# Order of the head of a macaron block: norms, router choices, weight maxima and splits

## The diff under test

The norm of block r + 2 now stands ahead of the choice of block r, with the finding of places of block r - 1 between its statistics and its normalisation; the transposed rows alternate between two buffers (`xnt` and `xnt_r`). GpSimd's power and scatter are ordered to match. All 24 maxima, the scales and all 24 splits come after the last choice and the tables. The first two x tiles of the FFN are normalised and split after 16 low halves on VectorE and 18 high halves on ScalarE. TensorE's and ScalarE's loops over blocks are written out. The token numbers are copied once for all blocks. Two waits of TensorE ahead of the attention's projections go.

```diff
--- before.py
+++ after.py
@@ -53,8 +53,8 @@
 WMIN = 1e-12
 EXPONENT = 0x7F800000
 SCALE_STEPS = 8
-LOOK = (4, 5)
-SPLIT = (6, 7)
+ROUTE_AHEAD = 2
+START_AT = 18
 OPEN = 1
 NORM_STEPS, ROUTE_STEPS, TABLE_STEPS = 3, 21, 18
 CONSTS = 6 + 2 * G + 3 + 3
@@ -252,6 +252,7 @@
                                                             sem("w_low"), sem("w_saved"))
         gu_done, silu_done, h_ready = sem("gu_done"), sem("silu_done"), sem("h_ready")
         h_high, h_split = sem("h_high"), sem("h_split")
+        max_found = sem("max_found")
         h_turned = [sem("h_turned0"), sem("h_turned1")]
         turn_open = sem("turn_open")
         d_done, y_ready, y_scattered, y_free = sem("d_done"), sem("y_ready"), sem("y_scattered"), sem("y_free")
@@ -369,13 +370,6 @@
 
             return 2 if k >= NGU else k % 2
 
-        def beside(r):
-
-            of = LOOK if r in LOOK else SPLIT
-            n = NMAT // len(of)
-            k = of.index(r) * n
-            return range(k, k + n // 3), range(k + n // 3, k + n)
-
         block = ctx.enter_context(nc.Block())
 
 
@@ -631,12 +625,13 @@
 
 
             pool.sem_inc(y_free, OPEN)
-            power(0, ln_t[:, 5, :], rows_in(0, tiles)[:, :, C_RSTD], 0)
-
-            for r in range(B):
-                if r < B - 1:
-                    power(r + 1, ln_t[:, 5, :], rows_in(r + 1, tiles)[:, :, C_RSTD], r + 1)
-                scatter(r, r, rows_in(r, tiles), r, scattered[0])
+            for r in range(ROUTE_AHEAD):
+                power(r, ln_t[:, 5, :], rows_in(r, tiles)[:, :, C_RSTD], r)
+            for r in range(B + 1):
+                if r + ROUTE_AHEAD < B:
+                    power(r + ROUTE_AHEAD, ln_t[:, 5, :], rows_in(r + ROUTE_AHEAD, tiles)[:, :, C_RSTD], r + ROUTE_AHEAD)
+                if r:
+                    scatter(r - 1, r - 1, rows_in(r - 1, tiles), r - 1, scattered[0])
             scatter_pads(0)
             pool.wait_ge(ratio_ready, 1)
             pool.tensor_tensor(qk_ratio[:, 1:2], qk_ratio[:, 0:1], mhalf[:, 0:1], ALU.pow).then_inc(root_ready, 1)
@@ -843,9 +838,17 @@
                     silu(j, 1, type(j) is int and j == 0)
                     high_h(j, 1)
 
+                if n == 0:
+                    for k in range(START_AT):
+                        high(k)
+                    high_x(0)
+                    high_x(1)
+                    for k in range(START_AT, NMAT):
+                        high(k)
                 nc.scalar.preload_act_table(ACT.Silu)
-                high_x(0)
-                high_x(1)
+                if n:
+                    high_x(0)
+                    high_x(1)
                 step(0, 0)
                 step(1, 1)
                 tile_loop(act, step)
@@ -854,20 +857,15 @@
 
 
             nc.scalar.preload_act_table(ACT.Exp)
-            copy_xnt(0)
-            with act.Fori(0, SPLIT[0]) as r:
-                exp_logits(r, bank[2])
-                copy_xnt(r + 1)
+            turned = (xnt, xnt_r)
+            copy_xnt(0, turned[0])
+            exp_logits(0, bank[2])
+            copy_xnt(1, turned[1])
+            for r in range(B - 1):
+                if r + ROUTE_AHEAD < B:
+                    copy_xnt(r + ROUTE_AHEAD, turned[r % 2])
+                exp_logits(r + 1, bank[2])
             act.wait_ge(scales_ready, 1)
-            for r in SPLIT:
-                now, later = beside(r)
-                for k in now:
-                    high(k)
-                exp_logits(r, bank[2])
-                if r < B - 1:
-                    copy_xnt(r + 1)
-                for k in later:
-                    high(k)
             ffn(0)
 
 
@@ -986,10 +984,12 @@
                 nc.tensor.matmul(rk[:, 0:TB * G], ones[:], seen[:, 0:TB].rearrange("p t g -> p (t g)"),
                                  start=False, stop=True).then_inc(rank_done, 1)
 
-            def ffn(n, tot):
+            def totals(tot):
+
+                nc.tensor.matmul(tot[:, 0:G], ones[:], seen[:, TB], start=True, stop=True).then_inc(totals_done, 1)
+
+            def ffn(n):
                 t0 = n * NS
-
-                nc.tensor.matmul(tot[:, 0:G], ones[:], seen[:, TB], start=True, stop=True).then_inc(totals_done, 1)
 
                 def parts(chunks):
 
@@ -1050,28 +1050,27 @@
 
             pe.wait_ge(const_made, CONSTS)
             pe.wait_ge(wr_loaded, 16 * (1 + G))
+            turned = (xnt, xnt_r)
             turn_batch(0)
-            with pe.Fori(0, SPLIT[0]) as r:
-                logits(r, r, bank[2])
-                turn_batch(r + 1)
+            logits(0, 0, bank[2], turned[0])
+            turn_batch(1)
+            for r in range(B):
+                if r + ROUTE_AHEAD < B:
+                    pe.wait_ge(xnt_ready, (r + ROUTE_AHEAD) * DC)
+                    turn_batch(r + ROUTE_AHEAD)
                 rank(r, bank[3])
+                if r < B - 1:
+                    logits(r + 1, r + 1, bank[2], turned[(r + 1) % 2])
+            totals(bank[2])
 
             pe.wait_ge(wmax_found, 1)
             nc.tensor.transpose(bank[4][0:NSPAN, 0:P], wm[:], ident[:]).then_inc(wmax_turned, 1)
             pe.wait_ge(wmax_diag, 1)
             nc.tensor.matmul(bank[5][:, 0:NSPAN], ones[0:NSPAN, :], wmt[:, 1:NSPAN + 1], start=True, stop=True).then_inc(wmax_spread, 1)
-            with pe.Fori(SPLIT[0], B - 1) as r:
-                logits(r, r, bank[2])
-                turn_batch(r + 1)
-                rank(r, bank[3])
-            logits(B - 1, B - 1, bank[2])
-            rank(B - 1, bank[3])
-            ffn(0, bank[2])
-
-
-
-            pe.wait_ge(aw_loaded, 16 * ATTN_LOADS)
-            pe.wait_ge(apads_made, 3)
+            ffn(0)
+
+
+
             pe.wait_ge(qk_scaled, 2)
 
             def project(m, w, chunks=range(DC)):
@@ -1244,7 +1243,8 @@
             turn_batch(route_use(B - 1))
             logits(2 * B - 1, route_use(B - 1), bank[7], xnt_r)
             rank(2 * B - 1, bank[6])
-            ffn(1, bank[7])
+            totals(bank[7])
+            ffn(1)
 
 
         @block.vector
@@ -1460,11 +1460,17 @@
                         finish(j - 2)
                     low_h(j, 1)
 
+                if n == 0:
+                    for k in range(START_AT - AHEAD):
+                        low(k)
                 norm_tile(0)
                 low_x(0)
                 expert_weights(0)
                 norm_tile(1)
                 low_x(1)
+                if n == 0:
+                    for k in range(START_AT - AHEAD, NMAT):
+                        low(k)
                 step(0, 0)
                 step(1, 1)
                 tile_loop(dve, step)
@@ -1475,16 +1481,13 @@
 
 
             dve.wait_ge(const_made, CONSTS)
-            dve.wait_ge(x_loaded[0], 16)
-            whole(stats_route(0, rows_in(0, tiles), rows_in(0, tiles_i), 0))
-            norm_route(0, rows_in(0, tiles))
-
             def largest(k):
-                nc.vector.tensor_reduce(wmax[:, k:k + 1], w32(k), AX.X, ALU.max, apply_absolute_value=True)
+                nc.vector.tensor_reduce(wmax[:, k:k + 1], w32(k), AX.X, ALU.max, apply_absolute_value=True).then_inc(max_found, 1)
 
             def scales():
 
                 step = Chain(dve, scale_step, 0)
+                dve.wait_ge(max_found, NMAT)
                 nc.vector.tensor_reduce(wm[:, 0:2], wmax[:, 0:NGU].rearrange("p (e w) -> p w e", w=2), AX.X, ALU.max)
                 nc.vector.tensor_reduce(wm[:, 2:3], wmax[:, NGU:NMAT], AX.X, ALU.max)
                 dve.wait_ge(qk_loaded, 16 * QK_LOADS)
@@ -1517,38 +1520,28 @@
                 nc.vector.scalar_tensor_tensor(out=w_part(k, 1), in0=w32(k), scalar=w_scale[:, i:i + 1],
                                                in1=w_part(k, 0), op0=ALU.mult, op1=ALU.subtract).then_inc(w_low, 1)
 
-            def route(r, x_count, between=None):
-
-                now, later = beside(r) if between else ((), ())
-                for k in now:
-                    between(k)
-                more = type(r) is not int or r < B - 1
-                if more:
-                    dve.wait_ge(*x_count)
-                    whole(stats_route(r + 1, rows_in(r + 1, tiles), rows_in(r + 1, tiles_i), (r + 1) * TB))
-                    norm_route(r + 1, rows_in(r + 1, tiles))
-                step = whole(choose(r, rows_in(r, tiles)))
-                if not more:
-
-                    find_place(r, r, bank[3], step)
-                    tables(0, bank[2])
-                for k in later:
-                    between(k)
-                if more:
-                    find_place(r, r, bank[3], step)
-
-            def came(r):
-
-                return x_loaded[r % 2], 16 * (r // 2 + 1)
-
-            for r in range(LOOK[0]):
-                route(r, came(r + 1))
+            def stats_rows(r):
+                dve.wait_ge(x_loaded[r % 2], 16 * (r // 2 + 1))
+                whole(norm_stats(r, rows_in(r, tiles), rows_in(r, tiles)[:, :, C_MEAN]))
+
+            nc.vector.tensor_copy(tiles_i[:, 0:NT, C_TOK], token_no[:])
```

(19 more changed lines are left out.)

## The computation

```python
x = hidden_states                                   # (8, 512, 256)
x = x + 0.5 * ffn(layernorm(x), macro_w, micro_w, gate_w, up_w, down_w)
x = x + attn(layernorm(x), Wq, bq, ..., pos_bias)   # windows of 128, stride 64
x = x + 0.5 * ffn(layernorm(x), ...)

def ffn(x, ...):                                    # 4096 tokens, 4 groups of 2 experts
    macro = sigmoid(xf @ macro_w)                   # 4 group scores, the best one is taken
    micro = sigmoid(einsum("td,gde->tge", xf, micro_w))     # both experts of the group
    w = (macro_full[:, :, None] * micro_full).reshape(T, 8)
    h = silu(einsum("td,edf->tef", xf, gate_w)) * einsum("td,edf->tef", xf, up_w)
    return einsum("te,tef,efd->td", w, h, down_w)
```

## Baseline

| | us |
|---|---|
| median of 3 runs (lowest, highest) | 1353.22 (1348.62, 1354.01) |
| the profiled execution's own time | 1357.0 |
| its span in the profile | 1355.3 |
| busy over the span: PE, DVE, ACT, POOL | 1094.5, 897.5, 670.0, 346.2 |
| busy in 60 to 90 us: PE, DVE, ACT, POOL | 9.73, 27.51, 1.59, 8.73 |
| busy in 120 to 150 us: PE, DVE, ACT, POOL | 7.85, 26.76, 17.13, 6.21 |
| first FFN matmul starts at | 168.98 |

### One profiled run, no edit

How to read it: one execution, slowest core, us unless ns; L and a number is a source line. 1 busy time by engine, 2 the same in 40 slices (tenths; PEclk the granted TensorE clock), 3 DMA queues, 4 the chain that set the end, 5 groups by cost and what they waited for, 6 DMA issues and landing times.

```text
span 1355.3 us, 30430 instructions
## 1 busy us (share of the span) xinstructions
PE 1094.5 (81%) x7627; PEld 704.3 (52%) x7628; DVE 897.5 (66%) x3515; ACT 670.0 (49%) x2354; POOL 346.2 (26%) x576
## 2 busy tenths in 40 slices
PE   4423099999999349998999989898853699999995
PEld 3422045556656225566666566666533366566653
DVE  5688855555555529898888889888944455555551
ACT  1004433333333128988878888788840233333331
POOL 3411401111111402325352625343442011111111
PEclk9999999999999679898989899998975899999997
DMA  8810157776555341440413132322007355555562
GB/s 271 304 39 16 55 120 187 184 177 151 116 118 114 109 101 38 112 101 20 133 50 101 59 92 70 81 91 61 33 32 279 79 123 115 117 122 115 117 118 47
DMA packets 249940, 148.00 MB, mean 109 GB/s; under 512 B 194736, under 2 KB 228656, under 8 KB 249072
## 3 DMA queue, kind: packets, MB, share of 16 engines
q1 hardware_dynamic: 243024, 128.04, 38.5%
q0 software_dynamic: 6816, 18.81, 4.4%
HBM read 58.26 MB, written 36.36 MB: 70 GB/s over the span
## 4 chain that ended last, share of the span: by engine, by line
PE 63%; DVE 8%; issue 5%; POOL 4%; DMA 4%; ACT 4%; SPq 1%; DVEq 0%; POOLq 0%; ACTq 0%
PE bank L1005 25%; PE bank L1015 13%; PE bank L963 6%; PE bank L1080 5%; PE bank L1142 4%; ACT w_all L929 3%; PE bank L1115 3%; PE bank L1102 3%; DVE w_all L1592 2%; PE bank L1153 2%; PE bank L977 1%; DVE w_all L1611 1%; DVE xa L1285 1%; DVE w_all L1517 1%; POOL sorted_rows L608 1%
## 5 line engine op out<-in xcount | busy, mean ns | idle before, releaser
L1005 PE MATMUL bank<-w_all,ctxt 128*128 x1680 | 388.4, 382 | 47.4 <-DMA ctxt<-ctxt 45.8
L929 ACT ACTIVATE w_all<-w_all 128x128 f32<-128x128 f32 x896 | 348.2, 391 | 100.0 <-DVE w_all L1592 97.8
L1005 PEld LDWEIGHTS bank<-w_all,ctxt 128*128 128x128 f16 x1680 | 165.2, 98 | 222.2 <-issue 55.9
L1592 DVE CUSTOM_DVE_ANT_0 w_all<-bank,w_all 128x128 f32<-128x128 f32 x896 | 205.7, 286 | 71.5 <-PE bank L1115 65.1
L1426 DVE SCALAR_TENSOR_TENSOR hb<-bank,ew,sl 128x512 f32<-128x512 f32 x140 | 105.1, 751 | 192.1 <-ACT sl L824 191.8
L1015 PE MATMUL bank<-w_all,qs 128*128 x1680 | 208.1, 274 | 5.5 <-DVE yt L1445 3.6
L824 ACT ACTIVATE sl<-bank,back 128x512 f32<-128x512 f32 x140 | 96.2, 687 | 200.1 <-PE bank L1005 200.1
L1015 PEld LDWEIGHTS bank<-w_all,qs 128*128 128x128 f16 x1680 | 164.8, 98 | 55.3 <-issue 7.0
L929 ACT ACTIVATION_READ_ACCUMULATOR w_all<-w_all 128x1 f32 x896 | 168.5, 188 | 0.0
L1611 DVE COPY w_all<-bank 128x512 f32<-128x512 f32 x224 | 153.8, 687 | 2.2 <-PE bank L963 2.2
L963 PE MATMUL bank<-ident,w_all 128*128 128x128 f32 x896 | 148.7, 292 | 4.7 <-ACT w_all L929 4.4
(11 more groups left out here) (215 smaller groups left out, 1404.4 us busy)
## 6 DMA issues: line engine op xcount, KB each, us to landing
big<-sorted_rows SPq DMA_DIRECT2D x70, 130.5 KB
saved<-w_all SPq DMA_DIRECT2D x16, 512.0 KB, 2.7
w_all<-saved SPq DMA_DIRECT2D x4, 2048.0 KB, 14.4
big<-spread SPq DMA_DIRECT2D x48, 128.0 KB, 5.1
w_all<-mid SPq DMA_DIRECT2D x9, 512.0 KB, 4.6
big<-in_L_attn_hidden_states SPq DMA_DIRECT2D x8, 512.0 KB, 4.6
w_all<-in_L_ffn_gate_w SPq DMA_DIRECT2D x8, 512.0 KB, 11.2
w_all<-in_L_ffn_up_w SPq DMA_DIRECT2D x8, 512.0 KB, 10.4
```

The costliest lines, as they stand in the source:

```text
L929: a = nc.scalar.activation(prob[:, u % NB, h], sbias[:, u % NB, h], ACT.Exp, bias=nmax[:, u % NB, h:h + 1], scale=-1.0, accum_out=rsum[:, ...
L1005: mm = nc.tensor.matmul(bank[2 * e + w][:], xt[:, par, hx, c, :], flat(gu16[:, bass.ds(g * E + e, 1), w, hw, c, :]), start=(i == 0), stop= ...
L1592: i = nc.vector.tensor_tensor_reduce(out=sbias[:, u % NB, h], in0=bank[u % 2][:, h * W:(h + 1) * W], in1=nbias[:, head(u, h)], scale=1.0, ...
```

## Forecast, written ahead of the run

VectorE was taken to set the pace until the first FFN matmul at 168.98 us; -16.8 + 5.1 + 8.0 - 4.9 = -8.6 us, passed on nearly whole, with a little kept back: 1345.0 us, range 1339 to 1351.

## On the chip

The edit saved 0.52% of the run time.

The kernel after took 1347.73 us, median of 11 runs (1342.45 to 1352.29); the kernel before in the same comparison 1354.26 us (1348.62 to 1360.12). The ratio is 0.9948, 95% interval 0.9927 to 0.9968. In microseconds that is 1354.26 x 0.0052 = 7.0 us less, with 4.3 to 9.9 us for the interval; the two medians themselves stand 6.5 us apart. The profiled execution took 1352.29 us, its span is 1350.5 us.

A forecast was written before the change was run, and what follows sets the result against it.

The forecast's parts named there:

- idle time and token copies gone: Ahead of the first FFN matmul: 14.4 us of normalisation waits, 1.8 us before the first exponential, 0.6 us of copies; together 16.8 us.
- Idle time ahead of the normalisation: VectorE's waits for GpSimd before normalising: of 19.1 us some 5 us remain, so 14.4 us gone.
- The last choices: Nothing fills their wait for rank, logits and exponential: 7.5 us per choice against 5.0 us of work, twice, 5.1 us added.
- The x tiles: First two tiles amid the low halves: tile 0 waits for the 18th high half, tile 1 for its load; about 8 us.
- From the last low half to the first matmul: Before the first FFN matmul: the 4.9 us disappear, as the x tiles are already turned.
- What reached the end: From the first FFN matmul on: third tile follows the same chain, rest keeps its order, so -8.6 us passes on nearly whole.
- the largest term: Normalisation waits: with norms two blocks ahead the scatter is done when the power is wanted; 14.4 us gone, first blocks counted.
- the short wait: VectorE's wait for GpSimd's power, near 1.17 us in the other blocks: place finding fills most of it.

## Looking back

### Why the prediction was right, and where its reasons failed

The forecast was 1345.0 us, 1339 to 1351, with 0.6 for faster by over 0.5%. The median is 1347.73 us, inside the range; the ratio of 0.9948 makes 0.52% or 7.0 us less than before. The bound of 0.5% lies inside the interval (0.9927 to 0.9968), so on which side of it the change falls is not settled.

**The main cause.** In the kernel before, VectorE idled 4.3 to 4.6 us ahead of the normalisation in three of the eight blocks, because GpSimd, which gives it the reciprocal root of the variance (the "power"), first had to issue the four scatters of the block whose places had just been found (from 22.99 to 27.97 us in the first such block, with the power at 28.00). That idle time could not be gained as long as the weight maxima stood in the midst of the blocks: the weights landed only at about 60.4 us, and the maxima began at 61.27. The change does both things at once. With GpSimd's order alone, in the kernel before, the first FFN matmul moved from 168.98 to 168.49 us, since VectorE then waited 8.66 us for the weights. With the maxima and splits behind the choices alone it moved to 180.61 us and the program took 0.7% more, since the wait of 4.3 to 4.6 us then showed in all six later blocks. With both, and nothing else of the change, it moved to 162.02 us with a ratio of 0.9954; the whole change has 162.34 us and 0.9948.

The rest of the change cancels itself. With the x tiles of the FFN put back behind the splits and all else of the change kept, the third tile starts at 172.55 us, against 176.61 with the two edits alone: finding the places one block later, the norm two blocks in front and the single token copy are worth 4.1 us together. Preparing the x tiles in the midst of the splits takes 4.0 us back (176.55).

**The sum, term by term.** The forecast had 16.8 us of idle time and token copies gone, 5.1 us of new waits at the last choices, 8.0 us for the two x tiles in the midst of the low halves, and 4.9 us less between the last low half and the first matmul: -8.6 us, a first matmul near 160.5 us. It came at 162.34.
- Idle time ahead of the normalisation: 5.9 us are left of 19.1, where the forecast counted 14.4 gone, that is 4.7 left. The splits ended 164.07 - 161.21 = 2.9 us sooner; with the 5.1 us of new waits and the 7.8 us of the x tiles added, 15.8 us were gained ahead of them, where 16.8 was forecast.
- The last choices: 2.55 + 2.51 = 5.1 us, as forecast. With four maxima put into these two waits the first matmul came 4.6 us sooner, so they lie on the path.
- The x tiles: low halves stood still from 143.4 to 151.2 us, 7.8 us, as forecast.
- From the last low half to the first matmul: 4.9 us became 1.1, not 0. The chain that ended last puts it down to TensorE's issue, and no run shows more. This term and the first, each about 1 us too favourable, are what was mis-sized.
- What reached the end: the third tile's matmuls start 6.8 us sooner and the program is 7.0 us shorter, so the step that the rest of the program keeps its time held, as far as an interval of 4.3 to 9.9 us can tell.

**The step that failed** is the reason given for the largest term: "with norms two blocks ahead the scatter is done when the power is wanted". The scatter is indeed done in time (the powers of the middle blocks still wait 2.1 to 2.7 us for VectorE), but not because of the two blocks. With the norm one block in front and all else of the change kept, the waits of blocks 2 to 7 stayed at 0.42 to 0.45 us and the first matmul came at 161.00 us, 1.3 us sooner than with two. With only GpSimd's order changed in the kernel before, norms and places untouched, the three long waits fell to 1.12 to 1.17 us. What removes the long wait is GpSimd's order: the power of a block no longer stands behind the scatter that has just become ready. Finding the places between statistics and normalisation then covers most of the short wait that is left, as forecast. The distance of two spares 1.9 us of waiting for the first exponential and costs 1.3 us of waiting for TensorE and a second uncovered wait of 2.5 us at the end. The size of the term was nearly right; an engineer who believed its reason would have kept the wrong part.

**What the forecast did not see** is the landing of the weights. It counted the removed waits as if they could always be had, and named nothing that makes the move of the maxima necessary; the trace of the kernel before shows it in the share of the DMA engines, 0.88 in 58 to 60 us and 0.19 in 60 to 62, a microsecond ahead of the first maximum at 61.27.

**What the change gives away.** Preparing the x tiles in the midst of the splits costs 7.8 us and spares 3.9 between the last low half and the third tile: with them behind the splits, the third tile starts 4.0 us sooner (172.55 us, ratio 0.9928). The forecast had priced this (8.0 against 4.9 us) and the 5.1 us of uncovered waits. They are why 13.2 us of waiting ahead of the normalisation, 1.8 us ahead of the first choice and the token copies went, and only 7 us came of it.

GpSimd's rows that carry the cause, timeline of the kernel before:

```profile
22.99 1.18 POOL L608 DMA_INDIRECT sorted_rows<-big,pos  x1 [9.13 <-issue]
...
27.01 0.96 POOL L608 DMA_INDIRECT sorted_rows<-big,pos  x1 [0.30 <-issue]
...
28.00 1.04 POOL L599 TENSOR_TENSOR big<-ln_t,mhalf 128x4 f32<-128x4 f32 x1
```

and of the kernel before with GpSimd's order changed and the maxima behind:

```profile
24.53 1.01 POOL L600 TENSOR_TENSOR big<-ln_t,mhalf 128x4 f32<-128x4 f32 x1 [10.66 <-DVE ln_t L1271]
...
25.73 1.31 POOL L609 DMA_INDIRECT sorted_rows<-big,pos  x1 [0.19 <-issue]
...
29.89 0.96 POOL L609 DMA_INDIRECT sorted_rows<-big,pos  x1 [0.30 <-issue]
...
34.44 1.04 POOL L600 TENSOR_TENSOR big<-ln_t,mhalf 128x4 f32<-128x4 f32 x1 [3.59 <-DVE ln_t L1271]
```

In the first the power follows the scatters; in the second it precedes them, and the scatters run beside VectorE's work. In both the four scatters of a block occupy GpSimd for about 5 us. By the Trainium skill's Perfetto Trace Analysis, section DMA Instruction — SWDGE (GPSIMD), such a row ends when the last descriptor is written and not when the data has moved. The trace agrees: the power starts 0.03 us after the last scatter's row ends (27.97 to 28.00 us), while a scatter takes 2.7 us from issue to landing in the median of all 32, and 6.3 us in the median of the 16 in the stretch from 20 to 66 us, beside the loading of the weights. So it is the issue of the scatters, not their landing, that the power waited for.

### What to carry to other kernels

A small operation that a busy engine waits for must not stand in a queue behind long work that was made ready at the same moment; ask for each wait what its releaser was doing, and change the order there before changing any distance. A wait that is removed is worth only the stretch to the next arrival, here the weights at 60 us, so look what comes in behind it, and move the work that needs it; two edits that are worth -0.5 and +11.6 us alone can be worth -7.0 together. Work that stands as filler in someone's waits is not free to move: put back some of it where the new waits are (four maxima brought 4.6 us). And two kernels that come out alike need not owe it to the same parts: here 4.1 us gained and 4.0 us lost stood side by side in the rest of the change.

### What the runs showed of the hardware

- Where the scatters run beside the normalisation, single normalisations of 128 x 256 took up to 567 ns; before, with the scatter always done first, all took 405 to 415 ns. In sum it is 0.7 us (11.8 against 11.1). One block whose normalisation also overlapped a scatter took the usual 1.38 us, so what exactly collides stays open.
- TensorE's first FFN matmul came 1.1 us after the last low half, although x tile and tables had long been there; with x tiles behind the splits this does not show, as the first tile's own preparation takes longer (4.2 us from the last low half to the first matmul).
